# Gated mixing of five branches: order of the first requests, a semaphore for each branch, buffers returned one by one

## The edit

The branches of group 0 are requested ahead of the tables. Each branch of each buffer set has a semaphore of its own, and GpSimd and VectorE wait for one branch at a time. VectorE counts a semaphore up after each weighted product, and the branch of group g + 2 is requested into a buffer when the product that read it is done. VectorE's wait for the tables and its four small constants come behind the statistics of group 0.

```diff
@@ -1388,28 +1388,29 @@
                  "shifted", "exped", "o_ms", "o_rms", "o_ready", "o_turned", "oT_ready", "y", "y_ready", "stored", "par_act", "squared", "sq_used")
         (loaded, dve, msq, rms, st_turned, st_ready, hid, hid_ready, logits, shifted, exped, o_ms, o_rms, o_ready,
          o_turned, oT_ready, y, y_ready, stored, par_act, squared, sq_used) = (ph.sem(s) for s in names)
-        branches = [ph.sem(f"branches{p}") for p in range(2)]
+        weighed = ph.sem("weighed")
+        branches = [[ph.sem(f"branches{p}{i}") for i in range(5)] for p in range(2)]
         flat = lambda t: t[:].rearrange("p g h d -> p (g h d)")
         with ph.block() as block:
 
             @block.sync
             def _(sp):
+                def load(g):
+                    for i in range(5):
+                        if g >= 2:
+                            sp.wait_ge(weighed, 5 * (g - 2) + i + 1)
+                        sp.dma_start(brs[g % 2][i][:].rearrange("p g h d -> p g (h d)"),
+                                     tiles_of(srcs[i])[:, g * G:(g + 1) * G, :]).then_inc(branches[g % 2][i], 16)
+
+                load(0)
                 for dst, src in ((xnT[:], halves_of(xnT_d)), (g1[:, 0:2], halves_of(a["g1_wT"][0:D, :])),
                                  (g1[0:ST, 2], a["g1_wT"][D:, :]), (g2[:], a["g2_wT"].rearrange("(k p) f -> p k f", p=P)),
                                  (ow[:], halves_of(a["o_wT"])), (ident[:], a["ident"]), (g1b[:], a["g1_b"]),
                                  (par[:], a["gate_par"]), (onorm[:], a["onorm"])):
                     sp.dma_start(dst, src).then_inc(loaded, 16)
-
-                def load(g):
-                    for i in range(5):
-                        sp.dma_start(brs[g % 2][i][:].rearrange("p g h d -> p g (h d)"),
-                                     tiles_of(srcs[i])[:, g * G:(g + 1) * G, :]).then_inc(branches[g % 2], 16)
-
-                load(0)
                 load(1)
                 for g in range(NG):
                     if g + 2 < NG:
-                        sp.wait_ge(o_ready, g + 1)
                         load(g + 2)
                     sp.wait_ge(y_ready, 4 * (g + 1))
                     sp.dma_start(tiles_of(out_d)[:, g * G:(g + 1) * G, :], res[:]).then_inc(stored, 16)
@@ -1510,8 +1511,8 @@
             @block.gpsimd
             def _(gp):
                 for g in range(NG):
-                    gp.wait_ge(branches[g % 2], 80 * (g // 2 + 1))
                     for i in range(5):
+                        gp.wait_ge(branches[g % 2][i], 16 * (g // 2 + 1))
                         if g or i:
                             gp.wait_ge(sq_used, 5 * g + i)
                         gp.tensor_tensor(flat(sq), flat(brs[g % 2][i]), flat(brs[g % 2][i]), ALU.mult).then_inc(squared, 1)
@@ -1520,20 +1521,12 @@
             def _(v):
                 link = chain_on(v, dve)
                 over = lambda t: t[:].rearrange("p (h s) -> p h s", s=5).unsqueeze(1).broadcast_to([P, G, H0, 5])
-                v.wait_ge(loaded, 16 * 9)
-                v.wait_ge(par_act, 2)
-                link(v.memset(epsc[:], 1e-5))
-
-                link(v.tensor_tensor(bias[:], par[:, 0], par[:, 1], ALU.add))
-                link(v.tensor_scalar(scl[:], fl[:], -4.0, 1.0, ALU.mult, ALU.add))
-                link(v.memset(fl[:].rearrange("p (h s) -> p h s", s=5)[:, :, 4:5], 0.0))
-
                 def stats(g):
                     br, st = brs[g % 2], sts[g % 2]
-                    v.wait_ge(branches[g % 2], 80 * (g // 2 + 1))
                     if g >= 2:
                         v.wait_ge(st_turned, g - 1)
                     for i in range(5):
+                        v.wait_ge(branches[g % 2][i], 16 * (g // 2 + 1))
                         v.reduce_sum(st[:, :, i, 0, :], br[i][:], AX.X)
                         v.tensor_reduce(st[:, :, i, 2, :], br[i][:], AX.X, ALU.max, apply_absolute_value=True)
                         v.wait_ge(squared, 5 * g + i + 1)
@@ -1561,8 +1554,10 @@
                     if g:
                         v.wait_ge(o_turned, g)
                     link(v.tensor_tensor(gh(o), gh(br[0]), wgt(0), ALU.mult))
+                    v.sem_inc(weighed, 1)
                     for i in range(1, 5):
                         link(v.tensor_tensor(gh(term), gh(br[i]), wgt(i), ALU.mult))
+                        v.sem_inc(weighed, 1)
                         link(v.tensor_tensor(flat(o), flat(o), flat(term), ALU.add))
                     link(v.tensor_tensor(flat(term), flat(o), flat(o), ALU.mult))
                     link(v.reduce_sum(red[:], term[:], AX.X))
@@ -1574,6 +1569,13 @@
                                     onorm[:].unsqueeze(1).broadcast_to([P, G, D]), ALU.mult).then_inc(o_ready, 1)
 
                 stats(0)
+                v.wait_ge(loaded, 16 * 9)
+                v.wait_ge(par_act, 2)
+                link(v.memset(epsc[:], 1e-5))
+
+                link(v.tensor_tensor(bias[:], par[:, 0], par[:, 1], ALU.add))
+                link(v.tensor_scalar(scl[:], fl[:], -4.0, 1.0, ALU.mult, ALU.add))
+                link(v.memset(fl[:].rearrange("p (h s) -> p h s", s=5)[:, :, 4:5], 0.0))
                 for g in range(NG):
                     if g + 1 < NG:
                         stats(g + 1)
```

## What the kernel has to compute

```python
gate_in = concatenate([hidden_states, _stats(short), _stats(long_), _stats(wide), _stats(delta_out), _stats(v)], -1)
hdn = gelu(gate_in @ g1_w.T + g1_b, approximate=False)
logits = (hdn @ g2_w.T + g2_b).reshape(b, Ll, H, 5)
...
logits = logits / exp(log_temp)[None, None, :, None]
p = softmax(logits, -1)
f = sigmoid(floor_logit)[None, None, :, None]
scale = 1.0 - 4.0 * f
w_ctx = f + scale * p[..., :4]
w_val = scale * p[..., 4:5]
o = w_ctx[..., 0:1] * short + w_ctx[..., 1:2] * long_ + w_ctx[..., 2:3] * wide + w_ctx[..., 3:4] * delta_out + w_val * v
o = o * rsqrt(mean(o * o, -1, keepdims=True) + 1e-05) * onorm_w
return o.reshape(b, Ll, HID) @ o_w.T
```

## Baseline

| | us |
|---|---|
| median of 3 runs (lowest, highest) | 5238.71 (5227.08, 5250.44) |
| profiled execution's own time | 5219.88 |
| its span | 5218.0 |
| TensorE busy in the span | 3805.6 (73%) |
| VectorE busy | 2695.7 (52%) |
| ScalarE busy | 1847.3 (35%) |
| GpSimd busy | 1770.7 (34%) |
| mean granted TensorE clock | 0.846 of full speed |

### One profiled run, no edit

One profiled execution on the slowest core, in us unless ns is written; L12 is line 12 of the kernel. 1 busy time (PEld: TensorE's weight loads), 2 busy tenths in 40 slices (PEclk: granted clock), 3 DMA queues, 4 the chain that ended last, 5 costly groups with the idle time before them and its releaser, 6 DMA issues. The chain is left out here.

```text
span 5218.0 us, 70004 instructions
## 1 busy us (share of the span) xinstructions
PE 3805.6 (73%) x22220; PEld 2197.8 (42%) x22220; DVE 2695.7 (52%) x3972; ACT 1847.3 (35%) x3142; POOL 1770.7 (34%) x2443
## 2 busy tenths in 40 slices
PE   2676777464278217599999999999999964476998
PEld 2225667243267114244444444444444422343554
DVE  3725521666100044566666666666666646596111
ACT  0311221111011002466666666666666640000111
POOL 0000000210200200466666666666666640000343
PEclk7866775666599658899999999999999986598999
DMA  3124457330444444776666666666676741302343
GB/s 139 33 93 110 109 131 210 111 97 8 143 147 145 153 172 158 231 230 211 209 213 217 216 211 214 213 211 214 212 213 213 221 147 46 109 0 70 101 109 76
DMA packets 550827, 791.61 MB, mean 152 GB/s; under 512 B 101921, under 2 KB 444478, under 8 KB 547147
## 3 DMA queue, kind: packets, MB, share of 16 engines
q1 hardware_dynamic: 504537, 709.51, 42.9%
q10 hardware_dynamic: 30610, 52.86, 4.0%
q0 software_dynamic: 15360, 25.00, 2.3%
HBM read 447.07 MB, written 339.53 MB: 151 GB/s over the span
## 5 line engine op out<-in xcount | busy, mean ns | idle before, releaser
L2105 ACT ACTIVATE att_PT<-att_ps 128x512 f32<-128x512 f32 x2048 | 1177.4, 596 | 682.6 <-PE att_ps L2048 629.9
L2048 PE MATMUL att_ps<-att_Q,att_K 105*128 105x512 bf16 (+7 forms) x2048 | 695.3, 347 | 142.3 <-ACT att_PT L2105 108.0
L2155 DVE TENSOR_REDUCE att_mh<-att_ps 128x1 f32<-128x768 f32 (+6 forms) x832 | 525.5, 657 | 386.0 <-PE att_ps L2027 378.4
L2149 DVE TENSOR_REDUCE att_mh<-att_ps 128x1 f32<-128x1024 f32 x448 | 547.5, 1222 | 262.0 <-PE att_ps L2027 261.4
L2027 PE MATMUL att_ps<-att_K,att_Q 111*128 111x512 bf16 (+7 forms) x2752 | 674.1, 328 | 1.1 <-DMA att_band<-att_sheared 1.1
L2057 PE MATMUL att_ps<-att_PT,att_V 128*32 128x512 f32 x4096 | 555.0, 614 | 0.8 <-ACT att_PT L2105 0.8
L2249 POOL TENSOR_TENSOR att_stage<-att_stage,att_one 128x256 f32<-128x256 f32 x512 | 313.8, 613 | 568.0 <-ACT att_stage L2121 547.1
L2048 PEld LDWEIGHTS att_ps<-att_Q,att_K 105*128 105x128 bf16 (+1 forms) x2048 | 202.3, 99 | 638.5 <-ACT att_PT L2105 534.6
L2220 POOL TENSOR_TENSOR att_near<-att_near,att_nm 128x384 f32<-128x384 f32 (+1 forms) x512 | 398.5, 800 | 0.0
L423 PE MATMUL moe_ps<-moe_xT,moe_win 128*128 128x256 f32 (+1 forms) x1024 | 344.8, 496 | 44.7 <-ACT moe_xT L447 44.7
L2121 ACT COPY att_stage<-att_ps 128x512 f32<-128x512 f32 x512 | 297.8, 582 | 45.2 <-PE att_ps L2002 45.1
(11 more groups left out here) (331 smaller groups left out, 5582.8 us busy)
## 6 DMA issues: line engine op xcount, KB each, us to landing
att_band<-att_sheared SPq DMA_DIRECT2D x512, 384.0 KB, 4.2
att_sheared<-att_stage SPq DMA_DIRECT2D x475, 384.0 KB, 3.0
moe_win<-in_l_w SPq DMA_DIRECT2D x32, 1024.0 KB, 5.3
att_sheared<-att_stage SPq DMA_DIRECT2D x37, 512.0 KB, 3.8
moe_wout<-in_l_w SPq DMA_DIRECT2D x16, 1024.0 KB, 8.6
att_Q<-q ACTq DMA_DIRECT2D x186, 64.0 KB, 3.9
att_K<-k ACTq DMA_DIRECT2D x186, 64.0 KB, 3.7
fir_band<-in_fir_bands ACTq DMA_DIRECT2D x16, 576.0 KB, 8.3
```

The costliest lines, as they stand in the source:

```text
L2048: mm = pe.matmul(bank[:, lo * P:hi * P], K[p][0:rows, j * P:(j + 1) * P], Q[p][0:rows, (4 * q + lo) * P:(4 * q + hi) * P], start=True, sto ...
L2105: act.activation(PT[:, n % PTS, :], ps[:, 4 + n % 2, :], ACT.Exp, scale=SCALE).then_inc(sem["pt"], 1)
L2149: v.reduce_max(mh[:, i, at:at + 1], cols_of(lo, hi), AX.X).then_inc(sem["sc_max"], 1)
L2155: v.reduce_max(mh[:, i, at:at + 1], cols_of(x, y), AX.X)
```

## Timing with the edit

The kernel now needs 1.0% less time.

| | before | after |
|---|---|---|
| median, us (lowest, highest) | 5242.86 (5227.08, 5250.44), 4 runs | 5186.9 (5181.34, 5188.37), 4 runs |
| ratio to before, 95% interval | | 0.9898 (0.9879 to 0.9917) |
| profiled execution, us | 5219.88 | 5188.37 |
| stage: first request to start of last multiply by the norm weights | 380.20 | 326.22 |

The kernel became 56 us faster, 1.0%. Stage lengths here go from the SyncE queue's first request of the stage to the start of VectorE's last instruction of the fourth weighted sum (908.31 to 1288.51 before, 908.21 to 1234.43 after).

The account below looks back on a forecast made before the run. The prediction took VectorE to bound the mixing stage: 26 us from the start plus 36 from the middle gaps less 1 for increments, 61 us off 5238.7, gave 5178 us, range 5160 to 5196.

Parts of the forecast that it names:

- The start: Start of the mixing stage: with the first branch requested first, reductions start near 914 instead of 940.27, bringing 26 us.
- The tables came in time: Start of the mixing stage: tables are in by about 941 in either order, before the first statistics end near 951.
- The two middle gaps: VectorE's idle 17.48 and 18.83 us before groups 2 and 3: buffers free earlier, so both close, 36.3 us.
- the fifth branch: Mixing stage before the change: three of VectorE's waits end with the fifth branch of a group.
- 4 to 6 us for a transfer: Middle of the mixing stage: each branch transfer needs 4 to 6 us, so all land before the sum ends at 1057.2.
- The costs: VectorE in the mixing stage: the twenty extra increments cost about 1 us.
- No new wait takes their place: Middle gaps: the PE and ScalarE have finished the group before by then, so closing the gaps brings no new wait.
- The slower side: Whole kernel: TensorE granted a clock of 0.82 against mean 0.846, about 5270 us; slower by over 0.5% had chance 0.01.

## Looking back

### Why the prediction was right, and where a term was off

The prediction was 5178 us, in a range of 5160 to 5196, as 61 us less than before. The kernel took 5186.9 us (ratio 0.9898, 0.9879 to 0.9917), 56 us less. The main cause is that VectorE, which sets the mixing stage's pace, no longer waits for branches: these waits were 31.96 us from the stage's first request to the first reduction and 17.48 and 18.83 us between groups, and are 5.98, 0 and 0 us now. The stage is 54.0 us shorter: 26.0 at the start and 36.3 in the gaps, 1.2 less waiting for TensorE and ScalarE, 9.0 more of VectorE's own time and 0.5 more waiting for its own result. That is 7 us less than the forecast 61; the further 2 us of the kernel's 56 are far inside the spread of its executions.

- **The start, forecast 26 us: 25.98 measured.** The first reduction started at 914.19, forecast near 914. Two parts of the change share it. With the new order of requests but both readers waiting for all five branches, it started 17.97 us after the first request: the order gives 14.0 us, the semaphores for each branch the other 12.0. The tables came in time, as forecast: VectorE had its constants straight behind the statistics, at 950.97.
- **The two middle gaps, forecast 36.3 us: 36.3 measured.** The prediction put this down to buffers coming free earlier. That closes them: with early return and the new order, but both readers waiting for all five branches, both gaps were 0. But most of it comes without early return too: with a semaphore for each branch alone in the old kernel, the gaps were 5.48 and 5.81 us, since the readers need only the first of five transfers to start. Once the semaphores are in, early return adds only the last 11.3 of the 36.3 us. The prediction named the fifth branch as what ended these waits and didn't draw this from it. Its 4 to 6 us for a transfer were close: the ten that were requested between products took 5.2 to 6.6 us.
- **The costs, forecast 1 us for twenty increments: about 9 us.** This is the term that was mis-sized, and no row stood behind it. VectorE's own time in the stage grew from 270.86 to 279.82 us. An increment took 0.11 us (a product starts 2.44 us before the next instruction, 2.33 without one), 2.0 us for nineteen of them; the twentieth lies in the 0.5 us wait for VectorE's own result. The four small constants, 0.7 us, moved behind the first reduction. And 6.3 us are two additions of 5.46 us in place of 2.29: the early branch lets GpSimd square it in the middle of the weighted sum. With GpSimd held back until the sum was finished, and nothing else altered, both additions took 2.29 us and the stage 318.1 us instead of 326.2. The kernel took 5172.2 us (5170.3 to 5181.0); the 14.7 us between the medians are more than the stage gained, and its ratio to before, 0.9878 (0.9862 to 0.9895), overlaps that of the changed kernel.
- **"No new wait takes their place", said of the gaps, missed that.** The prediction looked for waits on semaphores of TensorE and ScalarE, which indeed didn't grow (41.07 us before, 39.92 after), and not for what an engine off the path does with data that comes earlier. The trace of before already had the sign: a scale of 128x160 took 3.54 us at 973.58, and 0.25 in the other groups, because it stood beside a square that started at 973.42 and took 3.60. GpSimd's and VectorE's timelines before the change:

```profile
973.42 3.60 POOL L1517 TENSOR_TENSOR mix_sq<-mix_br 128x2048 f32<-128x2048 f32 x1 [3.05 <-DVE mix_st L1540]
...
1010.33 0.25 DVE L1543 TENSOR_SCALAR mix_st<-mix_st 128x160 f32<-128x160 f32 x1
```

- **Early return of the buffers hardly paid as it was written.** The changed kernel with the requests put back behind the normalisation and the increments taken out waits 11.3 us more for transfers, but its own time is 8.3 us less. Its stage took 335.6 us against 326.2, and 7.0 of these 9.4 us are waits for TensorE and ScalarE whose cause isn't shown. In the kernel's time no difference can be seen (5191.5 us, 5167.6 to 5203.5). It paid more with GpSimd held back: the stage then took 318.1 us, 17.4 us less than without early return. Waits for TensorE and ScalarE are 8.7 of that, and the other terms make 8.7: the 11.3 us of waiting for transfers are still saved, and the additions no longer cost 6.3.
- **The slower side didn't come.** The prediction's strongest way to a slower kernel was a granted clock of 0.82, at a price that was added up wrong: 3% of TensorE's 3806 busy us are some 115, which gives about 5290 us from 5178 and not 5270. The clock that TensorE was granted over the profiled span was 0.847 after and 0.846 before. The attention stage did vary: 2169.2 us in the profiled execution of before and 2192.0 in that of after, for the same work. The medians don't carry that difference, so it is taken for the spread of single executions; what makes it was not tried.

### What to carry to other kernels

Where a consumer waits for a group of transfers on one counter, look first at whether it could start on the first of them: that alone took 12 us of the start and 25 of 36 us of the gaps, for no work on the engines. Handing buffers back earlier also closes such gaps, but once the consumer starts on the first transfer only 11 of the 36 us were left for it. It comes second, and its price is not only the increments; data that arrive early wake another engine early, and that engine's instruction may land beside one that it holds up. When the bound engine is VectorE, hold GpSimd to stretches in which VectorE reduces: here that took 6.3 us of additions away and left every square at 3.60 us.

### What the runs showed of the hardware

In these traces GpSimd's squares, which read and write SBUF, and VectorE's instructions with two SBUF inputs don't overlap. In the changed kernel VectorE's product ran from 1007.17 to 1009.46. GpSimd's square started at 1007.91 and took 5.00 us instead of 3.60, as if it did its work from 1009.31 on. The addition of VectorE started at 1009.60 and took 5.46 us instead of 2.29, to 1015.06, which is 2.15 us behind the square's end at 1012.91. In the next group the numbers are 1084.09 and 4.41 us for the square, 1085.18 and 5.46 for the addition. So each waited for the whole of the other's instruction. VectorE's reductions, with one input, kept 2.27 to 2.29 us beside squares of 3.60. Its scales (`tensor_scalar`, one input) did not: 3.53 us in place of 0.25, and 2.25 in place of 0.18. Such a wait shows as a longer instruction and not as idle time.

The Trainium skill, "SBUF — State Buffer", section "SBUF: two separate sides", states this as an exclusive lock: VectorE, in a mode that uses two ports or with two SBUF inputs against a GpSimd instruction that reads SBUF, and GpSimd share a pair of ports, and whichever starts first has it for its whole instruction while the other "fully blocks". The traces here agree for the products and additions, 5.46 against 2.29 us and 5.00 against 3.60. The scales were held up as well; that they ran in a mode with two ports no trace here shows.

TensorE's granted clock changed between its two levels inside a gate. In the last gate of the changed kernel it was 0.50 of full speed (1.2 GHz) from 1149 to 1155 and 1.00 (2.4 GHz) from 1157 to 1176, and the same pair of 128x512 matmuls took 2.08 and 1.13 us. The low level was there behind an idle time of 20.67 us before this gate, but not only behind idle time: from 985 to 993, in the closing group of 64 small matmuls of the first gate, TensorE was busy throughout and the granted clock was 0.50. How soon the clock fell in that closing group differed between kernels (1.00 and 0.63 in its first 3 us), and the group took 10.47 or 13.18 us. VectorE's waits for TensorE and ScalarE in this stage ranged from 38.06 to 46.89 us; of the 7.0 us between the changed kernel and the one without early return, 2.7 are the wait for this group.
